# A graph-attention layer on one core: a deeper buffer of normed tiles, an earlier first load, and three type casts in another stage

## What was changed

There are eight buffers of normed tiles for four. ScalarE's copies of the products and everything that follows them on ScalarE stand two tiles further behind the norm (lags 6, 9, 11, 15 for 4, 7, 9, 13). The x of the second batch is loaded in the set-up block, and the load in the first batch's slots is left out. The root of the variance stands one tile later on ScalarE; its reciprocal and the shift stand one slot earlier on VectorE. The rows stage issues five casts for eight; the edge stage issues the three others, each unit three heads later than before.

```diff
--- before.py
+++ after.py
@@ -40,6 +40,7 @@
 SCALE = 64.0
 LN_EPS, HEAD_EPS = 1e-5, 1e-6
 NO_EDGE = -1e9
+CASTS_AHEAD = 5
 MAX_DST, MAX_SRC, MAX_COLUMN, MIN_H = 3.75, 40.0, 1.5625, 0.25
 
 
@@ -190,6 +191,8 @@
                 for row, to in ((bias, bias_b), (gamma, gamma_b), (beta, beta_b)):
                     flat = row.rearrange("h e -> (h e)").rearrange("(o n) -> o n", o=1)
                     sp.dma_start(to[:, :], flat.to_broadcast([P, DIM])).then_inc(broadcast, 16)
+                next_batch = x_rows[x_rows.shape[0] - 2 * tiles * P:x_rows.shape[0] - tiles * P, :]
+                sp.dma_start(tile_pairs(xt[1][:]), in_pairs(next_batch)).then_inc(x_loaded[1], 16)
                 sp.wait_ge(broadcast, 48)
 
             @block.gpsimd
@@ -260,8 +263,8 @@
     pairs = tiles // 2
     steps = batches // 2
     span = tiles * P
-    COPY_LAG, ACROSS_LAG, EXP_LAG, HI_LAG = 4, 7, 9, 13
-    LO_LAG = 7
+    COPY_LAG, ACROSS_LAG, EXP_LAG, HI_LAG = 6, 9, 11, 15
+    LO_LAG, NORMED = 7, 8
     PRODUCT_LAG, SCORE_LAG, SUM_LAG, UV_LAG = 1, 2, 3, 5
     edge_dram, at_bytes, at_loaded, edge_cast = turned
     WHOLES = 4
@@ -273,7 +276,7 @@
         deviation = sb(s, "deviation", [P, tiles], F32)
         rstd = [sb(s, f"rstd{q}", [P, tiles], F32) for q in (0, 1)]
         shift = [sb(s, f"shift{q}", [P, tiles], F32) for q in (0, 1)]
-        normed = [sb(s, f"normed{i}", [P, DIM], F32) for i in range(4)]
+        normed = [sb(s, f"normed{i}", [P, DIM], F32) for i in range(NORMED)]
         normed_t = [sb(s, f"normed_t{i}", [P, KC, 4 * P], F32) for i in (0, 1)]
         uv_exp = sb(s, "uv_exp", [P, tiles, HEADS, 2], F32)
         whole = [sb(s, f"whole{i}", [P, HEADS, 2, 2 * AUG], F32) for i in range(WHOLES)]
@@ -365,7 +368,7 @@
                                             ).then_inc(lo_done, 1)
 
                 def slots(b, q):
-                    if not is_at(b, batches):
+                    if b < CASTS_AHEAD:
                         cast_unit(nc, pool, adj_rows, edge_dram, edge_cast, b, q)
                     for r in range(pairs):
                         at_lo = lagging(b, q, r, LO_LAG, pairs)
@@ -409,7 +412,7 @@
 
                 def slots(b, q):
 
-                    if not (is_at(b, batches - 1) or is_at(b, batches)):
+                    if not (is_at(b, 0) or is_at(b, batches - 1) or is_at(b, batches)):
 
                         wait_apart(sp, normed_done, done(tiles * b - 1), passed)
                         load(b + 1, 1 - q)
@@ -444,8 +447,8 @@
                     if t == 0:
                         act.wait_ge(shift_done, done(b))
 
-                    act.wait_ge(transposed, freed(pairs * b + t // 2, 2))
-                    nc.scalar.activation(normed[t % 4][:], xt[q][:, t, :], ACT.Relu,
+                    act.wait_ge(transposed, freed(pairs * b + t // 2, NORMED // 2))
+                    nc.scalar.activation(normed[t % NORMED][:], xt[q][:, t, :], ACT.Relu,
                                          scale=rstd[q][:, t:t + 1], bias=shift[q][:, t:t + 1]
                                          ).then_inc(normed_done, 1)
 
@@ -504,7 +507,7 @@
                         at_hi = lagging(b, q, t, HI_LAG, tiles)
                         if at_hi and at_hi[2] % 2 == 1:
                             split_hi(at_hi[0], at_hi[1], at_hi[2] // 2)
-                        if t == tiles - 3 and not (is_at(b, batches - 1) or is_at(b, batches)):
+                        if t == tiles - 2 and not (is_at(b, batches - 1) or is_at(b, batches)):
                             take_deviation(b + 1)
 
                 take_deviation(0)
@@ -519,7 +522,7 @@
                         for k in range(KC):
                             last = nc.tensor.transpose(
                                 t_ps[r % 2][:, k, t * P:(t + 1) * P],
-                                normed[(2 * r + t) % 4][:, k * P:(k + 1) * P], ident32[:])
+                                normed[(2 * r + t) % NORMED][:, k * P:(k + 1) * P], ident32[:])
                     last.then_inc(transposed, 1)
 
                 def product(b, t):
@@ -719,10 +722,9 @@
                                     take_stats(b + 1, 1 - q, 4 * g)
                                 if r == min(g + 3, 5):
                                     take_mean_var(b + 1, 4 * g)
-                            if r == pairs - 1:
+                            if r == pairs - 2:
                                 invert_deviation(b + 1, 1 - q)
-                    if next_too:
-                        take_shift(b + 1, 1 - q)
+                                take_shift(b + 1, 1 - q)
 
                 dve.sem_inc(stats_done, groups)
                 for g in range(groups):
@@ -767,7 +769,6 @@
     chunks, halves = tiles // 4, 2
     half_tiles = tiles // halves
     COLS = 2 * AUG
-    CASTS_AHEAD = 8
     edge_dram, at, at_loaded, edge_cast = turned
     with ExitStack() as s:
         bits = [sb(s, f"bits{i}", [P, tiles // 2, 2 * span], U8) for i in (0, 1)]
@@ -844,7 +845,8 @@
                 for n in range(units - CASTS_AHEAD):
                     if n > 0:
                         pool.wait_ge(centred, done(n - 1))
-                    cast_unit(nc, pool, adj_rows, edge_dram, edge_cast, n + CASTS_AHEAD, n % 2)
+                    cast_unit(nc, pool, adj_rows, edge_dram, edge_cast, n + CASTS_AHEAD,
+                              (n + CASTS_AHEAD) % 2)
 
             @block.sync
             def _(sp):
```

## What the kernel has to compute

```python
# x: (8, 2048, 256) f32; adj: (8, 2048, 2048) int32, zeros and ones
h = relu(layernorm(x))
h = einsum('bnd,hde->bhne', h, W)                    # 4 heads of 64
e_src = einsum('bhne,hte->bhtn', h, a_src)
e_dst = einsum('bhne,hte->bhtn', h, a_dst)
weight = sum over t of (adj == t + 1) * (e_src[t] + e_dst[t])
weight = leaky_relu(weight, 0.01); weight = where(adj == 0, -1e9, weight)
dst = softmax(weight) @ h + bias
out = relu(dst) + h
out = (out - mean) / sqrt(var + 1e-6) * ln_gamma + ln_beta   # per head
return x + out
```

## Baseline

| | before |
|---|---|
| time, median of 3 runs | 1689.46 us |
| the profiled execution: its time, its span | 1688.72 us, 1686.9 us |
| set-up and rows stage, to the edge stage's first load | 0 to 370.69 us |
| edge stage | 370.69 to 1686.9 us |
| 110 to 150 us (rows stage): PE, DVE, ACT busy | 31.83, 28.09, 28.52 us of 40 |
| DMA engines' busy share there | 0.93 |
| share of the casts' queue in the 16 DMA engines' time, 70 to 340 us | 22.9% |
| the other queue (loads and stores) in the same time | 66.9% |

### Profiler output for the unedited kernel

One profiled execution on the slowest core, in us unless ns is written; L12 is line 12 of the kernel. 1 busy time (PEld: TensorE's weight loads), 2 busy tenths in 40 slices (PEclk: granted clock), 3 DMA queues, 4 the chain that ended last, 5 costly groups with the idle time before them and its releaser, 6 DMA issues. The chain is left out here.

```text
span 1686.9 us, 43768 instructions
## 1 busy us (share of the span) xinstructions
PE 1366.5 (81%) x17840; PEld 1198.3 (71%) x17840; DVE 1482.9 (88%) x2548; ACT 1298.9 (77%) x1201; POOL 157.3 (9%) x118
## 2 busy tenths in 40 slices
PE   4877778806997989798979898997989798988890
PEld 2444444406986988698878888887988698878880
DVE  3677766747999899899989998999899999999994
ACT  2776776729998788698778887889788798878800
POOL 0344444530000000000000000000000000000000
PEclk9999998957998999899989999999999899999995
DMA  6789888896349565856866685659565824444201
GB/s 141 183 256 266 254 253 242 220 289 202 79 112 175 137 182 102 152 127 176 133 121 180 136 157 139 148 124 195 144 179 105 160 103 152 106 101 156 70 2 51
DMA packets 215627, 261.99 MB, mean 155 GB/s; under 512 B 147144, under 2 KB 147536, under 8 KB 204880
## 3 DMA queue, kind: packets, MB, share of 16 engines
q1 hardware_dynamic: 212880, 225.62, 43.9%
q0 software_dynamic: 2560, 33.56, 19.2%
HBM read 253.12 MB, written 106.70 MB: 213 GB/s over the span
## 5 line engine op out<-in xcount | busy, mean ns | idle before, releaser
L1012 PE MATMUL m_ps<-uv,mask 128*128 128x130 f16 x8192 | 1028.4, 226 | 78.9 <-DVE other L1054 78.1
L1014 PE MATMUL m_ps<-uv,other 128*128 128x130 f16 x8192 | 1027.7, 227 | 1.6 <-issue 1.5
L937 ACT ACTIVATE bits<-s_row,neg_now 128x2048 int8<-128x2048 f32 x504 | 973.2, 1994 | 7.8 <-DMA s_row<-score_cols 4.3
L1012 PEld LDWEIGHTS m_ps<-uv,mask 128*128 128x128 fp8e4 x8192 | 831.1, 102 | 112.0 <-issue 111.9
L1014 PEld LDWEIGHTS m_ps<-uv,other 128*128 128x128 fp8e4 x8192 | 826.0, 101 | 0.9 <-issue 0.9
L1048 DVE TENSOR_TENSOR mask<-bits,at 128x1024 int32<-128x1024 int32 x256 | 311.4, 1217 | 14.8 <-PE m_ps L1014 9.1
L1054 DVE TENSOR_TENSOR other<-mask,at 128x1024 int32<-128x1024 int32 x256 | 311.9, 1219 | 0.0
L1006 PE MATMUL m_ps<-lone,eps_row 1*128 1x260 f16 x512 | 81.4, 279 | 122.2 <-DMA lone<-h_sum 50.3
L1071 DVE SCALAR_TENSOR_TENSOR parts<-m_ps,rho_now,v_part 128x130 f32<-128x130 f32 x512 | 144.5, 345 | 33.2 <-ACT v_part L946 33.2
L531 PE MATMUL h_ps<-wx,normed_t 128*128 128x296 f32 x512 | 153.8, 448 | 19.0 <-DVE score L623 19.0
L364 POOL TENSOR_TENSOR tables<-whole,tables 128x1040 f16<-128x1040 f32 x64 | 137.4, 2149 | 190.2 <-ACT tables L489 190.2
(11 more groups left out here) (82 smaller groups left out, 865.1 us busy)
## 6 DMA issues: line engine op xcount, KB each, us to landing
uv_rows<-tables SPq DMA_DIRECT2D x32, 1040.0 KB, 8.4
uv<-uv_rows SPq DMA_DIRECT2D x32, 1040.0 KB
edge_pairs<-adj_dram POOLq DMA_DIRECT2D x32, 1024.0 KB, 13.9
s_row<-score_cols SPq DMA_DIRECT2D x32, 1024.0 KB, 7.3
h_rows<-haug SPq DMA_DIRECT2D x8, 2080.0 KB
h_own<-h_rows SPq DMA_DIRECT2D x8, 2080.0 KB, 18.0
xt<-x_dram SPq DMA_DIRECT2D x8, 2048.0 KB, 19.7
y<-x_dram SPq DMA_DIRECT2D x8, 2048.0 KB, 19.0
```

The lines of the kernel that those rows point to most:

```text
L937: one = nc.scalar.activation(of_node(bits[q][:].bitcast(I8), j), s_row[q][:], ACT.Sign, scale=-1.0, bias=neg_now[q][:, j:j + 1])
L1012: nc.tensor.matmul(sums[:, it, 0:COLS], tile_of(mask[u % 2], j, it), uv[q][:, j, 0:COLS], start=False, stop=False)
L1014: last = nc.tensor.matmul(sums[:, it, COLS:2 * COLS], tile_of(other[u % 2], j, it), uv[q][:, j, COLS:2 * COLS], start=False, stop=j == til ...
```

## Timing with the edit

Change in run time: -2.5%.

The changed kernel takes 1650.13 us, the median of 4 runs (1648.31 to 1650.53), beside 1689.49 us (1689.03 to 1691.14) for the kernel before, here with a fourth run. The ratio is 0.9754 with a 95% interval of 0.9739 to 0.9769: 2.5% faster. The forecast was 1667 us in a range of 1655 to 1680 us.

A forecast was written before the change was run, and what follows sets the result against it. The prediction took a loop through the x load to pace each rows-stage batch, with no engine full. It summed -8 - 7 - 9 + 1 + 3 to a stated -22 us, so 1667 us, expected between 1655 and 1680.

The forecast's parts named there:

- a loop through the x load sets the pace of a batch: Rows stage: load, VectorE's statistics and ScalarE's last norm, which releases the next load, take 39.7 us, 20.2 the load.
- -1.5 us in each of five batches, -7: Rows stage: with eight buffers, later copies and the moved root, the x load goes out near 171 us, not 172.67.
- The first batch's wait, -8: First batch: the second batch's x, issued in the set-up about 6 us sooner, ends VectorE's 8.65 us wait: -8 us.
- Fewer casts, -9: Last three batches: no cast shares the DMA engines, two loads land some 4 us sooner, last batch runs freer: -9 us.
- The tail, +1: End of the rows stage: the tail, one slot longer, gives back 1 us.
- the edge stage, +3: Edge stage: three added casts cost 1.8% of their stretches, 2.9 us for three, +3 us at most.
- The way to a slower kernel: Later table store holds back the x load, 2 us a batch; late casts stall turns: 1696 us; chance of slower 0.04.

## Review

### Why the prediction missed: right in sign, too small by 17 us

**The main cause of the 2.5%** is the order of work between ScalarE and TensorE in the rows stage: ScalarE's copies placed two tiles later, and the root and shift placed earlier. With the copies and what follows them two tiles later and the root and shift moved, and still four buffers, the kernel ran at 0.9839 of before (0.9819 to 0.9858), and the rows stage ended 24.4 of its 37.8 us sooner. Two waits went by it. At the start of a batch ScalarE's first norm waited for the shift, and TensorE for the norm: 19.0 us of TensorE's time between 60 and 290 us. Inside a batch, ScalarE copied, between the two norms of a pair, the product that TensorE had made in the slot just before, and TensorE's next transposes waited for the second norm: the engines took turns, a slot at a time, for another 16.3 us. Of these 35.3 us 0.7 are left. With root and shift moved and eight buffers, but the copies where they were, the kernel ran at 0.9919 of before and the rows stage ended 11.6 us sooner; the waits at the batches' starts fell to 5.9 us and those inside stayed, at 16.8. The later copies on top brought 12.7 us more. So the two parts have about half each. Whether the eight buffers have a share in the 11.6 was not separated; with the copies moved they have none.

**The step that failed** is the first: that "a loop through the x load sets the pace of a batch", 39.7 us of which 20.2 the load, and from it the term of "-1.5 us in each of five batches, -7" for all that the later copies, the root and the shift do. The events of that loop did follow each other, and VectorE did wait 2.04 us for x. But a loop that closes in the trace with a short wait in it is not proof that it alone sets the pace. With every later cast moved clear of the load in the kernel before, x landed after 9.2 to 10.4 us for 20, and a batch took 39.2 us for 40.3: TensorE's 35.3 us of waits for the norm stayed, at 35.9. The waits of the kernel before already show them, four times VectorE's 8.6 us for x, and ScalarE's 13.3 us for the shift beside them; the sum gave them no term. The term of -7 measured -24.

**The sum itself** was added up wrongly: its five terms, -8, -7, -9, +1 and +3, make -20 us, or 1669.5 us, and not the -22 and 1667 that it states. The measured change is -39.4 us, outside the range either way.

**The first batch's wait, -8**: right. The reduction that ends the first batch came 7.3 us sooner than in the kernel that has the copies, root, shift and buffers of the change but not its early load; the wait of 8.65 us is gone.

**Fewer casts, -9**: right in mechanism for the loads, too large in sum. With the three casts moved to the edge stage and nothing else changed the kernel ran at 0.9965 of before, and the rows stage was 6.1 us shorter. A load of 20 us landed after 9, which is 11 us sooner and not 4, but of these only about 3 came through to each of two batches, as the other waits stood behind the load. The last batch did not run freer: it took 33.5 us in both.

**The tail, +1, and the edge stage, +3**: too large. From the last batch's sums to the edge stage it took 52.6 us for 52.4. The edge stage took 1247.1 us with 27 casts for 1247.7 with 24. The forecast read a cost of 1.8% (2223 matmuls for 2262 in 165 us) from a stretch with three casts beside one without; the two differ in more than casts, and three casts more did not lengthen the stage.

The parts add up: 24.3 for the copies, root, shift and buffers, 6.1 for the casts and 7.3 for the early load make 37.7 of the 37.8 us. The casts' share has another shape beside the new order, though: from the kernel without early load and moved casts to the changed one, six batches give 3.0 us and the stretch behind the last batch's sums 3.1, where it took 55.7 us. What lengthened that stretch there is open.

**The way to a slower kernel** that the forecast named, a later last table store that holds the x load back and late casts that stall turns, did not come. Each of the six loads of the changed kernel went out within 0.5 us of the end of ScalarE's last norm, and the table store ahead of it, where there is one, had gone out 3.1 to 3.8 us before the load; the loads went out 36.1 us apart in the mean, for 39.8 before, and the edge stage kept its length.

### What to carry to other kernels

Where engines run fixed lists, ask of each pair whether one's slot needs the other's slot of just before; two such needs in a ring make them take turns, and moving the copy one slot later in the list freed both here without any added buffer. Before a loop is called the pace, add up all waits of the stage by pair, as a wait that is taken away is worth only what the next one behind it allows. A wait that shrinks can come back as another on the same engine: with root and shift moved and eight buffers VectorE's wait for the transposes fell by 20.0 us and its wait for x rose by 19.3. So what a change is worth is read from the length of the stage, not from one wait.

### What the runs showed of the hardware

**A product on VectorE and a subtraction on GpSimd shut each other out.** The product of two SBUF tiles (`whole`) takes 691 ns as a median in both kernels, but up to 2.60 us, and is long more often the closer the engines run: 21 of 128 took over 0.8 us before and 44 after. Every one of these began while a subtraction on GpSimd ran and ended 0.55 to 0.57 us after that subtraction did, whatever was left of it. The other way round, 35 of GpSimd's 64 subtractions in the kernel after took over 2.15 us, up to 3.16, and 34 of them began while a product ran; none of the shorter ones did. The product's mean went from 899 to 1071 ns, which over 128 of them is 22 us of VectorE's time. The busy time of VectorE rose by 19.3 us in all, from 1482.9 to 1502.2, for the same instructions. In the kernel after, a subtraction on GpSimd and two products on VectorE:

```profile
200.58 2.31 POOL L367 TENSOR_TENSOR tables<-whole,tables 128x1040 f16<-128x1040 f32 x1 [0.81 <-ACT tables L492]
```

```profile
201.88 2.18 DVE L637 TENSOR_TENSOR whole<-haug,uv_exp 128x520 f32<-128x520 f32 x2
```

Two products take 1.30 us where nothing runs beside them; these took 2.18, and GpSimd's instruction ended at 202.89, 1.0 us after they began. By this VectorE, 87% busy, is now beside TensorE, 86% busy, in the rows stage. How much of the 22 us the kernel pays was not measured: no run keeps the two apart. The Trainium skill, page "SBUF — State Buffer", section "SBUF: two separate sides", has it that VectorE with two SBUF inputs and GpSimd reading SBUF hold a shared port pair as an exclusive lock for a whole instruction; by that rule the trace agrees, in the 1.0 us here and in the longest product, 2.60 us, which is less than a subtraction of 2.1 us and a product of 0.69 one after the other.

**A cast that moves beside a load holds the load up for as long as it moves.** The x load of 2 MB took 9.2 to 10.4 us when the cast came 15 us or more after it (9.0 to 9.5 in the rows stage with no cast), and 19.1 to 20.4 us when it was issued within 1.6 us of it. With the cast 5.8 to 6.0 us behind, the first four of the changed kernel's loads landed after 9.5, 21.3, 10.1 and 23.8 us. The queues of the kernel after (packets, MB, share of the 16 engines; q0 is the casts', q1 that of loads and stores) show what decides, from the issue of the load at 78.94 us to the first packet of the cast, and then while the cast moves:

```profile
q1 hardware_dynamic: 1579, 3.19, 104.3%
```

```profile
q0 software_dynamic: 80, 1.05, 83.1%
q1 hardware_dynamic: 414, 0.83, 18.3%
```

The first stretch is 8.4 us, the second, 87.3 to 99.3 us, 12.0 (a share can come out above 100%). So the queue of the load went from 3.19 MB in 8.4 us to 0.83 in 12.0. The load has 2.1 MB, so at least 1 MB of the 3.19 was older stores, and the load, not through yet, had to wait for the cast's end: it landed at 100.2 us. The load of 116.74 us had the queue nearly to itself (2.30 MB from its issue to the cast's first packet at 124.3 us) and landed at 126.8. The Trainium skill, page "DMA: Bandwidth & Descriptors", section "Queues, rings and completion order", says that each engine goes round its queues packet by packet. By that rule the trace agrees. The rows of the second stretch also give how unequal the turns are: by their shares of 16 engines over 12.0 us, a packet of the cast took 2.0 us in the mean and one of the other queue 0.08.
